# Second attention of a two-layer attention and expert kernel: inverse, transposes and mixing moved to later quarters

**Profiler page.** One profiled execution on the slowest core, in us unless ns is written; L12 is line 12 of the kernel. 1 busy time (PEld: TensorE's weight loads), 2 busy tenths in 40 slices (PEclk: granted clock), 3 DMA queues, 4 the chain that ended last, 5 costly groups with the idle time before them and its releaser, 6 DMA issues. The chain is left out here.

```text
span 779.9 us, 15881 instructions
## 1 busy us (share of the span) xinstructions
PE 650.4 (83%) x5159; PEld 501.9 (64%) x5159; DVE 534.0 (68%) x1129; ACT 476.6 (61%) x1162; POOL 330.2 (42%) x323
## 2 busy tenths in 40 slices
PE   4477778579999999995897889889797698899990
PEld 2356666368788888884685778677676465566660
DVE  8777999875878887877866778877878252233332
ACT  3456767458778888873455888787777342344440
POOL 4366887850333321103121545384666225333232
PEclk9867999659999999997999999999999899999995
DMA  4696555123999943204000112031200101111106
GB/s 128 148 252 144 120 123 95 18 57 84 179 187 186 193 86 80 55 1 148 1 0 6 47 50 90 6 115 43 67 27 15 36 28 32 56 43 38 42 18 162
DMA packets 121740, 62.52 MB, mean 80 GB/s; under 512 B 66098, under 2 KB 110005, under 8 KB 121536
## 3 DMA queue, kind: packets, MB, share of 16 engines
q1 hardware_dynamic: 96000, 45.71, 24.6%
q10 hardware_dynamic: 23392, 11.60, 9.5%
q0 software_dynamic: 2272, 4.24, 1.6%
HBM read 41.11 MB, written 19.83 MB: 78 GB/s over the span
## 5 line engine op out<-in xcount | busy, mean ns | idle before, releaser
L976 DVE TENSOR_TENSOR b_in_lo<-b_inner,b_in_hi 128x512 fp32r<-128x512 f32 x128 | 98.4, 802 | 40.9 <-ACT b_in_hi L912 40.9
L924 ACT ACTIVATE b_inner<-b_up,b_b_now 128x512 f32<-128x512 f32 x128 | 87.4, 686 | 31.8 <-PE b_up L677 30.4
L1782 ACT ACTIVATE f_expd<-f_s,f_negmax 128x128 f32<-128x128 f32 x256 | 90.6, 378 | 11.7 <-DVE f_negmax L1842 11.7
L1639 POOL TENSOR_TENSOR f_prob<-f_expd,f_rtotal 128x512 f32<-128x512 f32 x64 | 66.7, 1042 | 72.4 <-DVE f_rtotal L1850 69.7
L557 POOL TENSOR_TENSOR a_prob<-a_expd,a_rtotal 128x1024 f32<-128x1024 f32 x32 | 76.1, 2377 | 31.8 <-DVE a_rtotal L489 18.9
L912 ACT ACTIVATE b_in_hi<-b_inner 128x512 fp32r<-128x512 f32 x128 | 79.8, 632 | 0.0
L2138 DVE TENSOR_TENSOR d_inner<-d_relu,d_u 128x512 f32<-128x512 f32 x39 | 26.8, 688 | 71.0 <-PE d_u L2032 68.6
L2004 POOL DMA_INDIRECT expert_rows<-d_y,d_rows x39 | 38.0, 974 | 84.3 <-DVE d_y L2145 81.6
L668 POOL TENSOR_TENSOR b_w_hi<-b_w,b_zeros 128x512 fp32r<-128x512 f32 x14 | 21.3, 1518 | 109.0 <-PE b_down L677 57.0
L1690 PE MATMUL f_t<-ident,f_prob 128*128 128x128 f32 x256 | 41.1, 284 | 24.0 <-POOL f_prob L1639 23.9
L1782 ACT ACTIVATION_READ_ACCUMULATOR f_expd<-f_s,f_negmax 128x1 f32 x256 | 56.0, 219 | 0.0
(11 more groups left out here) (276 smaller groups left out, 1686.3 us busy)
## 6 DMA issues: line engine op xcount, KB each, us to landing
routed_rows<-b_empty ACTq DMA_DIRECT2D x1, 8385.0 KB, 78.8
b_gate_rows<-gate_rows SPq DMA_DIRECT2D x8, 1024.0 KB, 13.6
kn<-k_parts SPq DMA_DIRECT2D x16, 288.0 KB
qn<-q_parts SPq DMA_DIRECT2D x16, 288.0 KB
b_w<-in_W_dram SPq DMA_DIRECT2D x14, 256.0 KB, 12.8
d_rows<-routed_rows SPq DMA_DIRECT2D x39, 65.0 KB, 1.8
qk<-in_Wg_dram SPq DMA_DIRECT2D x8, 256.0 KB, 2.8
qk<-in_Wu_dram SPq DMA_DIRECT2D x8, 256.0 KB, 3.0
```

What stands on the lines that cost most here:

```text
L924: a.activation(inner[:, k % 2, c, :], up_ps[:, c, :], ACT.Gelu, bias=b1_now[:, b, c:c + 1]).then_inc(innered, 1)
L976: v.tensor_tensor(in_lo[:, k % 2, c, :], inner[:, k % 2, c, :], in_hi[:, k % 2, c, :].bitcast(F32), ALU.subtract).then_inc(in_lo_done, 1)
L1639: g.tensor_tensor(prob[:, q % 2, :, :], expd[:, q, :, :], rtotal[:, q, :].unsqueeze(2).broadcast_to([P, HQ, T]), ALU.mult).then_inc(probed, 1)
L1782: ins = a.activation(expd[:, q, j, :], s_ps[:, q, j, :], ACT.Exp, bias=negmax[:, q, j:j + 1], accum_out=total[:, q, j:j + 1])
```

**Old kernel.**

- median of 3 runs: 786.05 us (781.92 to 787.42)
- profiled execution: 781.64 us, span 779.9 us
- PE busy: 650.4 us (83%)
- DVE busy: 534.0 us (68%)
- ACT busy: 476.6 us (61%)
- POOL busy: 330.2 us (42%)

**Computes.**

```python
q = (Q @ wQ_w.T + wQ_b).reshape(N, -1, H, DK).transpose(0, 2, 1, 3)
k = (K @ wK_w.T + wK_b).reshape(N, -1, H, DK).transpose(0, 2, 1, 3)
v = (V @ wV_w.T + wV_b).reshape(N, -1, H, DV).transpose(0, 2, 1, 3)
scores = jnp.einsum('bhqd,bhkd->bhqk', q, k) * scale
scores = jnp.where(attnMask[:, None, :, :], jnp.float32(-10000.0), scores)
attns = jax.nn.softmax(scores, axis=-1)
out = jnp.einsum('bhqk,bhkd->bhqd', attns, v)
out = out.transpose(0, 2, 1, 3).reshape(N, -1, DV * H)
return out @ wOut_w.T + wOut_b
# experts of layer 1: logits = xt @ Wr, softmax, the two best of 8, their share as weights
```

**Patch.** The inverse of a quarter is taken one slot later by DVE, and its transposes and their copy one slot later by PE and ACT. PE mixes the first half of batch n-1 in quarter 2 of batch n and the second half of batch n-2 in quarter 0, projects n-2 in quarter 2, and makes the values of batch n in its own quarters 0 and 1; DVE copies those values ahead of its maximum. ACT copies the mix out between the exponentials and the copy of the transposes, one slot after the mix. The routing starts three slots later, some of its steps move by a slot, and the scatters of its third group go two to a slot. After the last slot, one more transpose, mix and projection remain.

```diff
--- before.py
+++ after.py
@@ -1613,7 +1613,7 @@
         def routing(s):
 
 
-            return [(k, s - slot(n1 + 1, 0)) for k, (n0, n1) in enumerate(route.GROUPS) if n1 < NB]
+            return [(k, s - slot(n1 + 1, 3)) for k, (n0, n1) in enumerate(route.GROUPS) if n1 < NB]
 
         with nc.Block() as block:
             @block.sync
@@ -1647,12 +1647,14 @@
                         batch.cut_columns(g, n + 1)
                     for q in range(NQ):
                         for k, at in routing(slot(n, q)):
-                            if at == 1:
+                            if at == 0:
                                 route.gpsimd_rstd(g, k)
-                            if at == 3:
+                            if at == 2:
                                 route.gpsimd_twice(g, k)
-                            if 0 <= at - 10 < route.scatters(k):
-                                route.gpsimd_scatter(g, k, at - 10)
+                            pace = 2 if k == 2 else 1
+                            if 0 <= pace * (at - 10) < route.scatters(k):
+                                for j in range(pace):
+                                    route.gpsimd_scatter(g, k, pace * (at - 10) + j)
                         if 4 <= slot(n, q) < 8:
                             route.gpsimd_constants(g, slot(n, q) - 4)
                         probabilities(n, q)
@@ -1719,15 +1721,17 @@
                         route.tensor_turn(t, v_ps[:], k)
 
                 def route_step(k, n, at):
-                    if at in (5, 9):
-                        t.wait_ge(x_done, n - 1)
                     if at == 5:
+                        t.wait_ge(x_done, n - 2)
                         route.tensor_logits(t, y_ps, k)
-                    if at == 9:
+
+                def route_rank(k, n, at):
+                    if at == 10:
+                        t.wait_ge(x_done, n - 2)
                         route.tensor_rank(t, y_ps, k)
 
                 def route_read(k, at):
-                    if at == 6:
+                    if at == 5:
                         t.wait_ge(route.xnT_done, k + 1)
                     if at == 7:
                         t.wait_ge(route.away_done, k + 1)
@@ -1741,29 +1745,36 @@
                     for q in range(NQ):
                         if q % 2 == 1 and slot(n, q) + 1 < SLOTS:
                             scores((slot(n, q) + 1) // 2)
-                        if q >= 2 and n + 1 < NB:
-                            for k, at in routing(slot(n, q)):
-                                if at == 6:
-                                    route_read(k, at)
-                            values(n + 1, q - 2)
-                        if slot(n, q) >= 2:
-                            turn(*from_slot(slot(n, q) - 2))
+                        for k, at in routing(slot(n, q)):
+                            route_rank(k, n, at)
+                        if slot(n, q) >= 3:
+                            turn(*from_slot(slot(n, q) - 3))
                         for k, at in routing(slot(n, q)):
                             route_turn(k, n, at)
-                        if q % 2 == 0 and n:
-                            mix(n - 1, q // 2)
-                        if q == 3 and n:
+                        if q == 2 and n:
+                            mix(n - 1, 0)
+                        if q == 0 and n >= 2:
+                            mix(n - 2, 1)
+                        if q < 2 and n:
+                            for k, at in routing(slot(n, q)):
+                                if at == 5:
+                                    route_read(k, at)
+                            values(n, q)
+                        if q == 2 and n >= 2:
                             for k, at in routing(slot(n, q)):
                                 if at in (7, 11):
                                     route_read(k, at)
-                            project(n - 1)
+                            project(n - 2)
                         for k, at in routing(slot(n, q)):
                             route_step(k, n, at)
-                        if slot(n, q) == SLOTS - 4:
+                        if slot(n, q) == SLOTS - 2:
                             t.wait_ge(valued, 2 * NB)
                             route.tensor_count(t, v_ps, 0)
-                        if slot(n, q) == SLOTS - 2:
+                        if slot(n, q) == SLOTS - 1:
                             route.tensor_spots(t, v_ps, 0)
+                turn(NB - 1, 1)
+                mix(NB - 2, 1)
+                project(NB - 2)
                 turn(NB - 1, 2)
                 mix(NB - 1, 0)
                 route.tensor_table(t, v_ps, 0)
@@ -1806,13 +1817,17 @@
                         s = slot(n, q)
                         if s >= 1:
                             exponentials(*from_slot(s - 1))
-                        if s >= 2:
-                            copy_turned(*from_slot(s - 2))
-                        if q % 2 == 0 and n:
-                            copy_out(n - 1, q // 2)
+                        if q == 3 and n:
+                            copy_out(n - 1, 0)
+                        if q == 1 and n >= 2:
+                            copy_out(n - 2, 1)
+                        if s >= 3:
+                            copy_turned(*from_slot(s - 3))
                         for k, at in routing(s):
                             route_step(k, at)
                 exponentials(NB - 1, 3)
+                copy_turned(NB - 1, 1)
+                copy_out(NB - 2, 1)
                 copy_turned(NB - 1, 2)
                 copy_out(NB - 1, 0)
                 copy_turned(NB - 1, 3)
@@ -1876,12 +1891,12 @@
                 copy_values(0, 1)
                 for n in range(NB):
                     for q in range(NQ):
+                        if q in (1, 2) and n:
+                            copy_values(n, q - 1)
                         maximum(n, q)
-                        if slot(n, q) >= 1:
-                            invert(*from_slot(slot(n, q) - 1))
-                        if q >= 2 and n + 1 < NB:
-                            copy_values(n + 1, q - 2)
-                        if q == 0 and n >= 2:
+                        if slot(n, q) >= 2:
+                            invert(*from_slot(slot(n, q) - 2))
+                        if q == 3 and n >= 2:
                             residual(n - 2)
                         for k, at in routing(slot(n, q)):
                             route_step(k, at)
@@ -1889,10 +1904,11 @@
                             route.vector_constants(v)
                         if slot(n, q) == SLOTS - 5:
                             route.vector_spread(v, 2, 0)
-                        if slot(n, q) == SLOTS - 3:
+                        if slot(n, q) == SLOTS - 2:
                             route.vector_valid(v, v_ps, 0)
                         if slot(n, q) == SLOTS - 1:
                             route.vector_hot(v, v_ps, 0)
+                invert(NB - 1, 2)
                 invert(NB - 1, 3)
                 v.wait_ge(x_done, NB - 2)
                 residual(NB - 2)
```

**Predicted.** No engine is full; the loop of a quarter through all engines sets the pace. Gains of 5 us (quiet batches) and 5 us (routing), less 2 to 3 us of drain, give about -8 us: 778 us, 8 times in 10 between 764 and 792.

**Effect.** The edit cost 2.4% of the run time.

The changed kernel took 805.71 us (median of 4 runs, 804.24 to 807.72) against 786.73 us before (also 4 runs): a ratio of 1.0245 with a 95% interval of 1.0211 to 1.028. It is slower by 2.4%, about 19 us. The profiled execution took 804.24 us, its span is 802.4 us.

The account below looks back on a forecast made before the run.

Parts of the forecast that it names:

- values, their copy, the maximum and the exponentials: In quarters 1 and 2 these become one chain, so some waiting comes back; no size of its own.
- from about 11.0 to 10.7 us: Predicted fall of a batch with hardly any routing, worth 5 us over 16 batches.
- The rival of the prediction: Bubbles at two single banks cost 0.5 us a batch, routing absorbs nothing, plus drain: 797 us; slower by over 1% 0.18.
- The routing: In batches with routing on DVE, extra slack absorbs half of the 10 us excess: 5 us gained.
- The drain: After the last slot, one more transpose, mix and projection cost at most a quarter, 2 to 3 us.
- the expected gain: Over the batches, 5 us from quiet batches and another 5 us from absorbed routing, before the drain's cost.

**Why the prediction was wrong.**

The prediction said 778 us, faster by 1%; the kernel took 805.7 us against 786.7. Point by point:

- **Main cause: DVE's inverse behind DVE's wait for the values.** The change gives inverse and multiplication a quarter more, but it also puts DVE's copy of the values at the head of quarters 1 and 2, behind matmuls that PE issues late in its own slot. DVE works in its program's order, so the inverse of an older quarter, whose exponentials were long done, stood behind that wait and behind the maximum. It released POOL late, POOL released PE's transposes late, and PE's order led from there to the next values. The loop closed once a batch and took 12.08 us, where a quiet batch (one with hardly any routing) had taken 10.77. With the inverse alone moved ahead of the copy the kernel took 784.95 us instead of 805.71, a quiet batch 11.1 us, and PE's wait for POOL between 440 and 600 us fell from 17.1 to 5.3 us; with the copy moved behind maximum and inverse the kernel took 784.6 us. That one order was worth as much as the whole loss.

- **The step that failed.** The prediction did name the chain "values, their copy, the maximum and the exponentials" in quarters 1 and 2, but it followed it only to the exponentials and let it take no more than a part of the gain. It did not ask what else stands behind the copy in DVE's program. It therefore let a quiet batch fall "from about 11.0 to 10.7 us". Both numbers were off: before it was 10.77 us, after it 12.08, and between 440 and 600 us DVE waited 25.1 us for the values. With the inverse freed and the maximum still behind the copy the kernel was as fast as with both freed (784.95 and 784.6 us), so the maximum was not the matter.

- **The rival of the prediction.** The way to a slower kernel that it named was waits at the two single PSUM banks, of the transposes and of the values, at 0.5 us a batch; with the routing absorbing nothing and the drain on top, that made 797 us. With the inverse freed, a quiet batch was 11.1 us, 0.3 us over that of before; there PE waited 0.78 us for ACT to empty the bank of transposes and was busy 10.2 us instead of 9.7. So PE's order, as far as the trace shows, costs about 0.3 us a batch, the smaller part; no run changed that order. The time lay beyond the rival's 797 us as well.

- **The routing.** The batches that carry the routing of the experts took longer than quiet ones; the prediction put this excess at 10 us and let half of it, 5 us, be absorbed. From the start of batch 5 to that of batch 15 the kernel took 124.1 us before, 16.4 us over ten quiet batches of 10.77. After the change it took 130.9 us, 10.1 us over ten quiet batches of 12.08; with the inverse freed 118.1 us, 7.1 us over ten of 11.1. So about 9 us were absorbed once the loop was gone: the direction was right, the excess and the gain were both put too low. The mean granted clock in this part was 0.99, 0.97 and 1.00 in these three traces, which holds some of the difference.

- **The drain.** One more transpose, mix and projection behind the last slot were put at a quarter at most, 2 to 3 us. From DVE's first mask copy of the last batch to the first matmul of the experts it took 22.6 us before and 33.3 us after: 10.7 us more. With the six scatters of the third group moved behind the last multiplication the kernel took 800.4 us, and this end was 31.7 us; with DVE's copy of the values behind the inverse it was 31.3 us, and with both edits still 31.3. So neither the scatters nor the loop holds most of it. The traces show what does: PE does the added steps one behind another, with ACT's copy of the mix ahead of the projection, and all of them ahead of the transposes that the kernel before also has in its drain. From the start of the added transposes to the start of those it took 4.3 us in the changed kernel at a granted clock of 1.00; as the clock fell to 0.50, its last mix and projection then took 1.72 and 3.79 us instead of 1.09 and 2.05. That is 6.6 of the 10.7 us. With the copy behind the inverse the added steps took 7.1 us, most of it at 0.50, of 8.7 us in all. So this term was mis-sized: 4.3 us at the upper clock and about 7 with the lower one. What the clock alone costs was not tried, and the other 4 us of the changed kernel are open but for the 1.6 us that moving the scatters took off its end.

- **What became of the expected gain.** With the inverse freed, the fifteen batches took 169.6 us against 174.5 before: 5 of the 10 us that the longer pipeline was to bring, all of it in the batches with routing and none in the quiet ones. The end took them back (30.3 us against 22.6 in the same trace), and the medians, 784.95 us and 786.79 us for the kernel before beside it, cannot be told apart.

**What to carry to other kernels.**

When a step is given one more slot of slack, look at each instruction that stands ahead of it in its engine's program: an engine that works in order hands on every wait, and slack in data is worth nothing behind a wait for something newer. Put the cheap instruction that releases other engines ahead of the one that waits. Look for the loop by finding the same instruction one period later in the timeline and following its releasers back; its length is the period, whatever the busy shares say.

**What the runs showed of the hardware.**

TensorE's granted clock was 1.00 from 440 to 450 us, in a quiet stretch of the changed kernel: 2.4 GHz. It was 0.50 from 630 to 640 us, in its drain: 1.2 GHz. Before the clock fell, PE had waited 2.75 us for POOL (until 620.35 us), 1.00 us for POOL (until 627.42 us) and 0.69 us for ACT (until 628.76 us). The same sixteen matmuls of a projection took 2.05 us at the upper level and 3.79 us at the lower. The Trainium skill, in "TensorE: Matmul & The Clock Gate", Part 1, says that the throttled state is the default and that activity releases it; this trace agrees, as the quiet stretch ran at 2.4 GHz and the projection at 1.2 GHz stands behind these waits. Which steps meet the lower level differed from kernel to kernel: in the changed kernel the projection added to the drain took 2.05 us and the last one 3.79 us; with the copy of the values behind the inverse the added one took 3.62 us and the last one 2.05 us. The durations seen in the full stage were thus too low a price for this drain.
